# First attention: statistics and sigmoid columns placed later, squares in two buffers, one chunk's norms in the second attention

**Profile.** One profiled execution on the slowest core, in us unless ns is written; L12 is line 12 of the kernel. 1 busy time (PEld: TensorE's weight loads), 2 busy tenths in 40 slices (PEclk: granted clock), 3 DMA queues, 4 the chain that ended last, 5 costly groups with the idle time before them and its releaser, 6 DMA issues.

```text
span 323.8 us, 5798 instructions; the slowest of 8 cores (318.0 to 323.8 us)
## 1 busy us (share of the span) xinstructions
PE 289.6 (89%) x2184; PEld 178.2 (55%) x2184; DVE 205.0 (63%) x501; ACT 179.8 (56%) x373; POOL 116.0 (36%) x146
## 2 busy tenths in 40 slices
PE   2978799999799898989899889999899999989897
PEld 1734566765465444645564344444455557755696
DVE  3686975365324477799755465999899930435552
ACT  3832355666533633545575666998969961143272
POOL 4064967055861485998005297000000000011120
PEclk9978989999957999999999999999999999979999
DMA  6465599513000000000000000000000000493000
GB/s 147 143 176 144 128 324 310 117 48 94 0 2 0 13 8 0 2 2 3 3 0 2 0 2 0 0 1 0 1 2 0 2 0 0 98 348 166 2 2 6
DMA packets 10519, 18.59 MB, mean 57 GB/s; under 512 B 3180, under 2 KB 8984, under 8 KB 9980
## 3 DMA queue, kind: packets, MB, share of 16 engines
q1 hardware_dynamic: 10238, 17.62, 18.9%
q10 hardware_dynamic: 254, 0.61, 0.7%
HBM read 13.59 MB, written 0.05 MB: 42 GB/s over the span
## 4 chain that ended last, share of the span: by engine, by line
PE 62%; DVE 18%; ACT 11%; issue 4%; DMA 2%; SPq 1%; POOL 1%; DVEq 0%; ACTq 0%; POOLq 0%
PE psum L398 59%; DVE tops L1561 6%; ACT arena L1240 6%; SPq L2085 1%; DMA pack_tokens<-in_tokens 1%; DVE mask_words L1556 1%; DVE queries L1591 1%; POOL row_stat L1324 1%; PE psum L404 1%; DMA arena<-arena 1%; ACT arena L1285 1%; ACT xnT L995 1%; DVE arena L1975 1%; ACT M L1086 1%; ACT arena L1055 1%
## 5 line engine op out<-in xcount | busy, mean ns | idle before, releaser
L1055 ACT ACTIVATE arena<-psum 121x800 f32<-121x800 f32 x40 | 33.5, 839 | 40.5 <-PE psum L398 40.4
L1324 POOL TENSOR_TENSOR row_stat<-row_stat,exponents 100x1 f32<-100x1 f32 x9 | 4.9, 547 | 128.5 <-DVE row_stat L1507 128.5
L398 PE MATMUL psum<-arena 121*9 121x100 f32 (+4 forms) x888 | 39.3, 262 | 0.0
L398 PE MATMUL psum<-arena,queries 96*100 96x361 bf16 (+1 forms) x144 | 33.5, 327 | 4.9 <-DMA arena<-arena 1.9
L398 PE MATMUL psum<-qeff,xkT 128*121 128x400 f32 (+2 forms) x104 | 36.8, 506 | 1.1 <-ACT arena L1240 1.0
L1240 ACT ACTIVATE arena<-psum,kbias,rk 121x100 f32<-121x100 f32 (+2 forms) x104 | 35.1, 444 | 4.6 <-PE psum L398 4.6
L1556 DVE CUSTOM_DVE_ANT_0 mask_words<-psum,mask_words 100x722 bf16<-100x722 f32 x32 | 28.5, 907 | 14.2 <-PE psum L398 13.8
L1400 POOL TENSOR_TENSOR rk<-n,exponents 121x16 f32<-121x16 f32 x12 | 35.6, 2963 | 1.0
L398 PEld LDWEIGHTS psum<-arena 121*9 121x9 f32 (+4 forms) x888 | 26.7, 101 | 11.9 <-issue 7.6
L398 PE MATMUL psum<-arena,ctxn 121*128 121x400 f32 (+1 forms) x96 | 32.7, 500 | 0.0
L398 PE MATMUL psum<-queries,arena 104*121 104x200 bf16 (+3 forms) x200 | 31.1, 260 | 0.9 <-DVE queries L1591 0.6
(11 more groups left out here) (410 smaller groups left out, 462.1 us busy)
## 6 DMA issues: line engine op xcount, KB each, us to landing
arena<-in_expert_W SPq DMA_DIRECT2D x2, 2048.0 KB, 14.8
arena<-arena SPq DMA_DIRECT2D x18, 180.5 KB, 3.8
pack_layer<-in_layer SPq DMA_DIRECT2D x1, 2757.0 KB, 17.9
pack_layer<-in_layer SPq DMA_DIRECT2D x1, 1681.5 KB, 10.1
arena<-arena SPq DMA_DIRECT2D x12, 90.2 KB, 2.1
ctxT<-in_ctxT SPq DMA_DIRECT2D x2, 361.0 KB, 6.2
pack_layer<-in_layer SPq DMA_DIRECT2D x1, 696.5 KB, 20.5
ctxn<-in_ctx SPq DMA_DIRECT2D x1, 665.5 KB
```

Of the source, the lines that this page charges most:

```text
L398: return pe.matmul(o, l, r, start=start, stop=stop, skip_group_check=True)
L1055: taken(act.activation(P3[0:CK, d % PROBS, :, :], slot(s, CK, GW), ACT.Exp))
L1324: pool.tensor_tensor(row_stat[0:T, 1:2], row_stat[0:T, 0:1], exponents[0:T, 0, 0:1], ALU.pow).then_inc(sem("deviation_inverted"), 1)
```

**Old kernel.**

| | before |
|---|---|
| time, median of 3 runs | 324.84 us (324.34 to 325.71) |
| the profiled execution's own time | 325.54 us |
| its span on the slowest core (core 2) | 323.8 us |
| spans of the 8 cores | 318.0 to 323.8 us |
| mean granted TensorE clock of the cores | 0.958 (core 2) to 0.989 (cores 3 and 7) |
| busy: TensorE, VectorE, ScalarE, GpSimd | 289.6, 205.0, 179.8, 116.0 us |
| TensorE's share of the chain that ended last | 62% |

**Computes.**

```python
# layer 0, attention (mask over the keys), 16 heads of 8
attn = jnp.einsum('bhqc,bhkc->bhqk', qh, kh) * SCALE
attn = jnp.where(mask == 0, -jnp.inf, attn)
attn = jax.nn.softmax(attn, axis=-1)
out = jnp.einsum('bhqk,bhkc->bhqc', attn, vh)
...
# layer 1, attention: two softmaxes, mixed by a gate of each head
gate = jax.nn.sigmoid(g).reshape(1, H, 1, 1)
out = h_main * (1.0 - gate) + h_aux * gate
...
# layer 2, attention over the normalised context, 16 heads of 64
xn = layernorm(x, ln_x_g, ln_x_b)
kv = jnp.concatenate([xn @ Wkv, ln @ Wkv], axis=1)
...
def rmsnorm(x, gamma, eps=1e-08):
    n = jnp.linalg.norm(x, axis=-1, keepdims=True) * x.shape[-1] ** (-0.5)
    return x / jnp.maximum(n, eps) * gamma
kn = rmsnorm(k, kn_g)
```

**Modification.** In the first attention, the context statistics of VectorE go from ("exp", 0, 3) and ("exp", 0, 5) to ("row", 1) and ("exp", 1, 0). The step "gate_exps" is split: ScalarE's exponentials stay behind ("exp", 3, 3), VectorE's sigmoid columns (`prepare_head_gates`, and with it the ones written into `ctxn`) go behind ("exp", 3, 4). The sums of squares that were last in the list now stand ahead of the last gather. Chunk 2 (and in the FFN chunk 4) is squared into `mB`, the others into `added`. The first attention has the norms of 3 chunks and not 4, the FFN still 2 (now 3 and 4), the second attention 4 and not 3, the fourth at ("exp", 1, 1) and ("exp", 2, 1).

```diff
--- before.py
+++ after.py
@@ -115,11 +115,12 @@
 def with_preparations(layer):
 
     steps = attention_steps(layer)
-    later = {("exp", 0, 3): ("context_stats", 0), ("exp", 0, 5): ("context_stats", 1), ("exp", 3, 1): ("key_mask",),
+    later = {("row", 1): ("context_stats", 0), ("exp", 1, 0): ("context_stats", 1), ("exp", 3, 1): ("key_mask",),
              ("exp", 1, 1): ("keys1", 0), ("exp", 1, 2): ("affine",), ("exp", 1, 3): ("keys1", 1),
              ("exp", 1, 4): ("context", 0), ("exp", 2, 0): ("context", 1),
              ("exp", 2, 1): ("values1", 0), ("exp", 2, 3): ("values1", 1),
-             ("exp", 3, 2): ("slots_turned",), ("exp", 3, 3): ("gate_exps",), ("exp", 3, 5): ("slots_bias",)}
+             ("exp", 3, 2): ("slots_turned",), ("exp", 3, 3): ("gate_exps",),
+             ("exp", 3, 4): ("gate_columns",), ("exp", 3, 5): ("slots_bias",)}
     if layer:
         later = {("max", 0, 0, 0): ("slot_weights", 0), ("max", 0, 2, 0): ("slot_weights", 1),
                  ("exp", 3, 0): ("ternary",), ("heads", 3): ("norm", NORMS_SLOTS[0], 0)}
@@ -143,18 +144,20 @@
             out.append(("norm", c, half))
             if half == 1 and not layer:
                 unsummed.append(c)
-    return out + [("norm_sum", c) for c in unsummed]
+    at = out.index(("gather", GROUPS - 1))
+    return out[:at] + [("norm_sum", c) for c in unsummed] + out[at:]
 
 
 
 NORM_PLACES = [
-    [("exp", 2, cp) for cp in (1, 2, 4, 5)] + [("exp", 3, cp) for cp in (0, 1, 3, 4)],
-    [("max", 0, 1, 0), ("max", 0, 3, 0), ("max", 0, 1, 1), ("max", 0, 2, 1), ("max", 0, 3, 1), ("own_max", 0)]]
-
-
-
-
-NORMS0, NORMS_FFN, NORMS1, NORMS_SLOTS = range(0, 4), range(4, 6), range(6, 9), range(9, NCH)
+    [("exp", 2, 1), ("exp", 2, 2), ("exp", 2, 4), ("exp", 3, 0), ("exp", 3, 1), ("exp", 3, 3)],
+    [("max", 0, 1, 0), ("max", 0, 3, 0), ("max", 0, 1, 1), ("max", 0, 2, 1), ("max", 0, 3, 1), ("own_max", 0),
+     ("exp", 1, 1), ("exp", 2, 1)]]
+
+
+
+
+NORMS0, NORMS_FFN, NORMS1, NORMS_SLOTS = range(0, 3), range(3, 5), range(5, 9), range(9, NCH)
 COUNTED = DH + 1
 VALUES_AFTER = NCH - 2
 PAIR_OF_ONES = 1.0 + 0x3F80 / 2 ** 23
@@ -346,7 +349,7 @@
         qnT = added[:, 0:8 * T].rearrange("p (t q) -> p t q", t=8)
         latent_values = added[0:T, 0:H * COUNTED].rearrange("p (h d) -> p h d", h=H)
         key_squares = [(S_all[:, c, :] if c in NORMS_SLOTS else stack_words[0][:, (c - NORMS1[0]) * H * DH:] if c in NORMS1
-                        else mB if c > NORMS_FFN[0] else added)[:, 0:H * DH] for c in range(NCH)]
+                        else mB if c in (NORMS0[-1], NORMS_FFN[-1]) else added)[:, 0:H * DH] for c in range(NCH)]
         latent_squares = S_all[0:T, NCH, 0:H * DH]
         carried = mB
         values2 = qeff.rearrange("p h q -> p (h q)")[0:T, 0:H * DH]
@@ -1027,12 +1030,12 @@
 
             def square_keys(c, half):
                 s = ring.take(act, ("norm", c, half), "act")
-                if half == 0 and c == NORMS_FFN[1]:
+                if half == 0 and c == NORMS0[-1]:
 
                     act.wait_ge(sem("keys1_part2"), 2)
-                elif half == 0 and 0 < c <= NORMS_FFN[0]:
-
-                    act.wait_ge(sem("squares_summed"), c)
+                elif half == 0 and c <= NORMS_FFN[-1] and c > 0:
+
+                    act.wait_ge(sem("squares_summed"), max(c - 1, 1))
                 taken(act.activation(key_squares[c][0:ROWS[c], half * BANK:(half + 1) * BANK], bank(s, ROWS[c], BANK), ACT.Square))
 
             def attention(layer):
@@ -1432,12 +1435,16 @@
             for c in NORMS_FFN:
                 fold_squares(c)
                 reduce_squares(c)
-            for k, c in enumerate(NORMS1):
+            for k, c in enumerate(NORMS1[:-1]):
                 if k == 1:
                     pool.wait_ge(sem("shift_placed"), GROUPS + 1)
                 fold_squares(c)
                 reduce_squares(c)
-            for c in (NORMS0[-1], *NORMS_FFN, *NORMS1):
+            for c in (NORMS0[-1], *NORMS_FFN):
+                key_norms(c)
+            fold_squares(NORMS1[-1])
+            reduce_squares(NORMS1[-1])
+            for c in NORMS1:
                 key_norms(c)
 
             invert_deviation()
@@ -1640,7 +1647,7 @@
                         s = ring.take(dve, step, "dve")
                         dve.tensor_scalar(small[:, 8:9], bank(s + 1, D, 1), 1.0 / NSLOT, None, ALU.mult)
                         taken(dve.tensor_copy(slotsT, bank(s, D, NSLOT)))
-                    elif kind == "gate_exps":
+                    elif kind == "gate_columns":
                         prepare_head_gates()
                     elif kind == "slots_bias":
                         s = ring.take(dve, step, "dve")
```

**Predicted.** TensorE was taken to bound the first attention except at two gaps. The terms -1.6 -1.2 +1.0 -1.7 -2.1 -1.2 +1.6 gave -5.2 us on the slowest core, to about 319.6 us, range 316.4 to 323.2.

**After the run.** New time over old: 0.988, so faster.

The changed kernel takes 320.8 us (median of 4 runs, 319.39 to 321.82), the kernel before 325.27 us in the runs beside it (its lowest 324.34). The ratio is 0.988, 95% interval 0.9847 to 0.9913: 3.9 us faster, with 2.8 to 5.0 us in the interval. (Ratios, and times given singly, are of runs in which no die was slowed as a whole; the medians are of all runs.) The profiled execution took 321.59 us.

The account below looks back on a forecast made before the run.

Parts of the forecast that it names:

- moving the statistics: First attention, groups 0 to 2: 1.6 us less gap, 1.2 us less low-clock work, 1.0 us given back.
- the chunk's move: Chunk 3's norm from first to second attention: 2.1 us saved in the first, about 1.6 us paid in the second.
- the wait in the last group: First attention, second gap: TensorE's 1.71 us wait for ScalarE's square ends, 1.7 us less, plus 1.2 us for the clock.
- the shorter first gap: First attention, among group 1's maxima: TensorE's 1.95 us idle gap shrinks by about 1.6 us.
- the clock behind it: First attention, after the first gap: some 1.2 us of work at the lower clock goes.
- the strongest way to slower: Statistics stop TensorE again in group 2, low clock moves, second attention pays 2.1 us and more: 327 us; slower chance 0.05.
- chunk 2's own buffer: First attention, second gap: chunk 2 squares into its own buffer; with later columns nothing ends in the wait, 1.7 us less.
- the next gap would only take the drop over: End of the first attention: the clock drop may move to the next gap, so 0.8 us is taken off 2.0 us.
- its price there: Second attention, TensorE and VectorE both tight: the two added matmuls and their slots cost about 1.6 us of 2.1.
- leaving the first attention: Chunk 3's two steps, 1.04 us of matmuls each, leave a path TensorE sets: 2.1 us less.

**Why the prediction was right.**

It forecast 319.6 us (316.4 to 323.2) and faster; 320.8 us was measured, ratio 0.988 (0.9847 to 0.9913). The direction and the main source of the gain were right, a wait in the last group of the first attention. But three terms of the sum were off: 1.8 us credited to moving the statistics didn't come in the stretches where they stand, the chunk's move was to gain 0.5 us and lost 0.4, and the wait in the last group was worth 1.1 us more than forecast. That these partly cancel is luck; the 5.2 us of the sum were 3.9.

Below, a stretch is the time from one row step (VectorE writes a group's shift into the queries; the groups are 0 to 3) to the next, or from group 3's row step to the turned heads, the end of the first attention.

**The main cause of the gain is that the wait in group 3 is gone.** Before, VectorE's sigmoid columns waited for ScalarE's exponentials and stood ahead of the sum of chunk 2's squares. The sum came 1.3 us after GpSimd had folded the squares, ScalarE's next square waited for it, and TensorE for ScalarE: a gap of 1.71 us, behind which the granted clock fell to 0.50 on seven of the eight cores. After the change no square waits there, and the stretch to the turned heads fell from 20.27 us (mean of the cores; 18.18 to 21.67) to 14.85 us on every core. Of these 5.4 us, 1.4 are the missing chunk's matmuls (16.29 us with the chunk put back), and 4.0 are the wait and the clock.

What took the wait away can't be given to one part of the change. With the columns moved alone, the rest as before, the stretch was 16.97 us, 3.3 us less, and the time fell by 1.7 us (interval 0.4 to 3.0). But with the columns alone put back in the changed kernel it was 15.63 us, so the other parts without the columns' move bring 4.6 of the 5.4 us. In the order columns, second buffer, chunk the 5.4 us split into 3.3, 0.7 and 1.4 (the 0.7 with the statistics moved as well); in another order they split otherwise. By the order of the list a second buffer alone, or one chunk fewer alone, would free every square of this attention from the sum behind the columns; neither was run on the kernel before.

The gap without a fall of the clock had cost one core 1.2 us (18.18 less the 16.97 of the columns moved alone, which still has a gap of 0.50 us); where the clock fell it cost up to 4.7 us (21.67). So the clock behind a gap can be worth more than the gap.

**The statistics: the step that missed.** The prediction took 1.6 us for the shorter first gap and 1.2 us for the clock behind it, and gave back only 1.0 us for the 3.6 us of statistics that now stand ahead of group 2's first maximum. The first 1.6 us came (the stretch to group 1's row step went from 12.73 to 11.19 us), but the next stretch grew by 1.5 us (17.32 to 18.81 us): TensorE's gap moved by one stage, 1.95 us before, 1.97 us after, and the low clock with it, on six cores before and on five after. This is what the prediction itself had named as the strongest way to slower. With the statistics alone put back, the two stretches took 30.33 us against the changed kernel's 30.00: the move is worth 0.3 us there, 0.4 us over all kernels run, not 1.8, and on cores whose clock stayed up it costs 0.4 us (28.94 before, 29.35 after). The two halves stood in one piece of 3.7 us between two maxima, and TensorE, which may work ahead only by the ring's three PSUM slots, stood idle for 1.97 us behind it. With only the second half put four maxima further, the gap was gone and the stretch 1.2 us shorter.

**The wait in group 3: right, and mis-sized.** The prediction had 1.7 us for the gap and 1.2 us for the clock, 2.9 us together; the two measured 4.0 us. It gave part of the credit to chunk 2's own buffer. In the kernel as changed that buffer brings nothing: with three chunks in one buffer the stretch stays at 14.85 us, since TensorE runs ahead over ScalarE's wait of 1.18 us. It also feared that the next gap would only take the drop over; it didn't: from the turned heads to the second attention's first row step it took 26.2 us before and after (27.6 us on one core of before).

**The chunk in the second attention: the price was right, the credit too large.** 1.6 us were forecast as its price there, 1.8 us measured (0.8 and 1.0 us in the two groups that got a step). But leaving the first attention gave only 1.4 us and not 2.1, because one of the two steps that left this stretch had stood in the wait for the row step and cost 0.6 us. So this part of the change loses 0.4 us: with the chunk put back the stretch in the first attention took 1.4 us more and the second attention 1.8 us less.

**The rest.** The slowest core's time also carries the clock later on. From the second attention's heads to the end most cores took 154.5 to 155.1 us, and cores 6 and 7 of the changed kernel 158.2 and 158.4 us, at a granted clock of 0.81 from 288 us on; before, the worst there were 156.5 and 156.6 us, on the two cores whose clock fell at about 187 us. With the statistics alone put back the clock fell at that place on six cores, with them moved on none, and the median time was 323.05 us (ratio 0.9909, 0.9872 to 0.9947). So it stays open whether the statistics' place does something for the time outside its own stretches. The sum of the stretches on the mean core (3.6 us) and the time of the slowest core (3.9 us) needn't agree to better than 1 us, and nothing finer can be drawn from the times.

**What to carry to other kernels.**

When a small piece of work stands in an engine's list ahead of something that another engine waits for, follow the chain of order through both engines: here 1.7 us of columns held up a 0.4 us sum, the sum a square, and the square TensorE. A chain like this can be broken at any of its links, and once it is broken at one, breaking it at another brings little: put single parts back into the new kernel as well as single parts into the old one before you credit any of them.

A wait that the engine's lead covers costs nothing (1.18 us of ScalarE's in one kernel here); one that is not covered costs the gap and possibly the clock behind it, which here came to twice the gap and more. And work that is moved out of one gap must be split to the size that the lead covers, or it opens the same gap at its new place: compare whole stretches from one common instruction to the next, not the gap that was aimed at, and compare cores with the same clock.

**What the runs showed of the hardware that was not expected.**

**VectorE instructions of one to sixteen columns took up to 1.4 us while GpSimd worked, and ended with GpSimd's.** The comparison of 8 columns in the row step took 0.17 us in the changed kernel (core 7, 55.09 us) and 1.39 us at the same step with the second half of the statistics moved four maxima later. VectorE's and GpSimd's rows of that kernel's core 1:

```profile
52.80 1.39 DVE L1585 TENSOR_SCALAR flag<-mx 100x8 f32<-100x8 f32 x1
```

```profile
52.69 1.47 POOL L1371 TENSOR_TENSOR ctxn<-ctxn,moments 121x768 f32<-121x768 f32 x1 [0.18 <-POOL ctxn L1371]
```

The sigmoid columns show it too. Their first instruction took 0.46 to 0.48 us before and 0.95 to 0.97 us after, both under GpSimd's folding of squares; with the columns moved alone on the kernel before it took 0.16 to 0.17 us, where the folding was over and GpSimd was in a power of 16 columns (2.92 us). With the columns put back in the changed kernel, two later ones of one column took 0.86 and 0.76 us (core 1) under the fold, against 0.16 and 0.22 us in all other kernels. In the cases followed here the held instruction ended 0.01 to 0.03 us after a GpSimd TENSOR_TENSOR: 54.19 us after 54.16, 84.57 after 84.54, 83.21 after 83.19, 84.00 after 83.99. GpSimd's being busy alone doesn't hold them, as the power shows. The instructions so held read and write SBUF only; one that reads PSUM, the reciprocal of the shares (100x4), took 0.18 us in the same kernel at 50.58 us of core 1, inside a GpSimd TENSOR_TENSOR that ran from 49.49 to 50.97 us, and 0.17 or 0.18 us elsewhere in the first attention.

The Trainium skill (GPSIMD Engine Reference, Key points) says that GpSimd shares its SBUF interfaces with VectorE and collides with VectorE instructions that have two SBUF inputs or run in a 2-port mode; the two of 0.86 and 0.76 us do have two such inputs. For the others, with one input, no row shows the mode.

**The clock had a third value at the end.** From 288 us on in the changed kernel's profiled execution, cores 6 and 7 ran at 0.81, neither 2.4 nor 1.2 GHz. Windows of cores 6 and 4, same stretch:

```profile
295.00:305.00 10.00, 9.67 (x61) 7.59 (x62) 6.72 (x34) 4.43 (x17) 2.77 (x3) 0.81 0.01 2
```

```profile
295.00:305.00 10.00, 9.05 (x68) 7.04 (x66) 6.35 (x31) 4.14 (x20) 2.33 (x3) 1.00 0.01 2
```

It cost them about 3.5 us (158.3 against 154.8 us from the second attention's heads to the end). Four of the eight profiled executions have it, each on two neighbouring cores (6 and 7; 0 and 1 with the statistics put back and with one buffer; 4 and 5 with the columns moved alone), each from 287 to 290 us on to the end. The Trainium skill (TensorE: Matmul & The Clock Gate, Part 1) names such a state, 13/16 of full speed, and describes it as a current limit that takes a whole die. The value agrees with the 0.81; the extent doesn't, for cores 4 and 5 of the same die had 1.00 in this stretch. What set it off in these cores wasn't tried.
